# Attention scores computed four tiles at a time with stationary weights, two mask casts moved ahead of the values, and a diagonal correction moved to the last stage of a two-layer graph kernel

## The diff under test

Scores: for four tiles together `Wa` is the stationary operand and 512 columns move; the 16 x 512 results are copied to `ds_T` (16 x 4096), sent to DRAM from there and transposed back to `d_s`, 32 small transposes at the end. Loads of x come in eighths, with W behind the first two, and the statistics wait for each eighth. Values: both mask casts of an iteration stand ahead of its values. Third stage: the correction is gone from `products_out`, and one semaphore step with it; the last stage applies it to the loaded self part with two operations from `gh` and `gl`. Buffers are laid over others for the room (`stats`, `mv`, `ds_T`), and the pads of `parts` are set later.

```diff
@@ buffers
-        XT0 = 2 * FC + 1
+        XT0 = 2 * FC
         XQ = NT // 4
+        SB = 4
+            ds_T = parts[:].rearrange("p e h t v -> p (e h t v)").bitcast(F32)[0:2 * H, 0:N]
@@ sync: loads
-                    sp.dma_start(Wl, W.rearrange("(c p) f -> p c f", p=P)).then_inc(w_in, 16)
                     for b in range(4):
...
+                        dst = fused[:, 0:XQ, :] if b == 0 else XTb[:, (b - 1) * XQ:b * XQ, :]
+                        for i in range(2):
+                            ts, t0 = slice(i * XQ // 2, (i + 1) * XQ // 2), b * XQ + i * XQ // 2
+                            sp.dma_start(dst[:, ts, :], x[t0 * P:(t0 + XQ // 2) * P, :].rearrange("(t p) f -> p t f", p=P)
+                                         ).then_inc(x_in[2 * b + i], 16)
+                        if b == 0:
+                            sp.dma_start(Wl, W.rearrange("(c p) f -> p c f", p=P)).then_inc(w_in, 16)
                     for n in range(2 * MD + 2):
                         load_half(n)
-                    sp.wait_ge(sT_ready, 1)
-                    for b in range(NB):
-                        sp.dma_start(s_rows[b].rearrange("h (k p) -> k h p", p=P), s_T[b * KB:(b + 1) * KB]).then_inc(s_out, 16)
+                    sp.wait_ge(sT_ready, NT // SB)
+                    sp.dma_start(s_rows.rearrange("b h i -> h b i"), ds_T[H:2 * H, :].rearrange("h (b i) -> h b i", b=NB)).then_inc(s_out, 16)
@@ vector
-                        dve.wait_ge(x_in[b], 32 if b * XQ < XT0 < (b + 1) * XQ else 16)
                         for t in range(b * XQ, (b + 1) * XQ):
+                            if t % (XQ // 2) == 0:
+                                dve.wait_ge(x_in[t // (XQ // 2)], 16)
                             nc.vector.bn_stats(stats[:, t, :], xt(t)).then_inc(stats_done, 1)
...
+                    def scores_out(q):
+
+                        dve.wait_ge(sT_ps, q + 1)
+                        nc.vector.tensor_copy(ds_T[:, q * SB * P:(q + 1) * SB * P], PS[0:2 * H, B_S + q % 2, :]).then_inc(sT_ready, 1)
+
                     dve.wait_ge(ident_set, 6)
-                    for n in range(2 * MA + 2):
-                        cast(n)
-
-                    dve.wait_ge(ds_ps, NT)
+                    for q in range(NT // SB):
+                        if q == NT // SB - MA:
+                            cast(0)
+                            cast(1)
+                        scores_out(q)
+                        if q >= NT // SB - MA:
+                            u = q - (NT // SB - MA) + 1
+                            cast(2 * u)
+                            cast(2 * u + 1)
+
+                    dve.wait_ge(ds_ps, 1)
...
                         n = 2 * (MD + m + 1)
                         if n < 2 * NT:
                             cast(n)
+                            cast(n + 1)
                         for t in range(4 * m // 3, 4 * (m + 1) // 3):
                             value(t, 0)
                             value(t, 1)
...
-                        if n < 2 * NT:
-                            cast(n + 1)
@@ tensor
-                    def scores(t):
-                        pe.wait_ge(h0T_ready, t + 1)
+                    def scores(q):
+                        pe.wait_ge(h0T_ready, SB * (q + 1))
+                        if q >= 2:
+                            pe.wait_ge(sT_ready, q - 1)
+                        b, o = q // 2, q % 2 * SB
+                        rows = fused[:, o:o + SB, :] if b == 0 else XTb[:, (b - 1) * XQ + o:(b - 1) * XQ + o + SB, :]
                         for k in range(FC):
-                            last = nc.tensor.matmul(PS[:, B_DS, t * 2 * H:(t + 1) * 2 * H], xt(t)[:, k * P:(k + 1) * P], Wa[:, k, :],
-                                                    start=k == 0, stop=k == FC - 1, skip_group_check=True)
-                        last.then_inc(ds_ps, 1)
+                            last = nc.tensor.matmul(PS[0:2 * H, B_S + q % 2, :], Wa[:, k, :], rows[:, :, k * P:(k + 1) * P],
+                                                    start=k == 0, stop=k == FC - 1)
+                        last.then_inc(sT_ps, 1)
...
-                        scores(t)
+                        if t % SB == SB - 1:
+                            scores(t // SB)
...
+                    pe.wait_ge(sT_ready, NT // SB)
+                    for t in range(NT):
+                        last = nc.tensor.transpose(PS[:, B_DS, t * 2 * H:(t + 1) * 2 * H], ds_T[:, t * P:(t + 1) * P], identf[0:2 * H, 0:2 * H])
+                    last.then_inc(ds_ps, 1)
                     mask_tile(MA)
-                    pe.wait_ge(ds_ready, 1)
-                    for h in range(H):
-                        last = nc.tensor.transpose(PS[0:NT, B_T + h // 4, (h % 4) * P:(h % 4 + 1) * P], d_s[:, :, H + h], identf[:])
-                    last.then_inc(sT_ps, 1)
                     mask_tile(MA + 1)
                     mask_tile(MA + 2)
-                    pe.wait_ge(sT_ready, 1)
@@ third stage, vector
-                        dve.wait_ge(self_ready, 2 * t + 3)
                         dve.wait_ge(gh_ready, t + 1)
-                        nc.vector.scalar_tensor_tensor(out=sf[:, k % 2], in0=PS[:, 4 + k % 2, :], scalar=own[:, bass.ds(t, 1)],
-                                                       in1=sf[:, k % 2], op0=ALU.mult, op1=ALU.add).then_inc(self_ready, 1)
@@ third stage, tensor: products
                         pe.wait_ge(hT_ready, t + 3)
-                        pe.wait_ge(self_ready, 2 * t + 2)
+                        pe.wait_ge(self_ready, t + 1)
                         pe.wait_ge(gl_ready, t + 1)
@@ last stage, vector
                             dve.wait_ge(xs_ld[ti], (b + 1) * 16)
+                            for n, g_ in enumerate((gh, gl)):
+                                nc.vector.scalar_tensor_tensor(out=xs[:, ti, 1, :], in0=g_[:, bass.ds(t, 1)].rearrange("p o f -> p (o f)"),
+                                                               scalar=own[:, bass.ds(t, 1)], in1=xs[:, ti, 1, :],
+                                                               op0=ALU.mult, op1=ALU.add).then_inc(own_out, 1)
+                                dve.wait_ge(own_out, 2 * t + n + 1)
```

More of the change, by code:

```diff
@@ L85, in build @@
         rdeg = sb(whole, "rdeg", [P, NT], F32)
+        own = sb(whole, "own", [P, NT], F32)
         no_loop = sb(whole, "no_loop", [P, NT], F32)
@@ L129, in build @@
             nmr = sb(ctx, "nmr", [P, NT], F32)
-            stats = sb(ctx, "stats", [P, NT, 6], F32)
-            mv = sb(ctx, "mv", [P, NT, 2], F32)
-            ve, sd, tmp = (sb(ctx, n, [P, NT], F32) for n in ("ve", "sd", "tmp"))
+            stats = bias_row[:, 0:6 * NT].rearrange("p (t c) -> p t c", c=6)
+            mv = bias_row[:, 6 * NT:8 * NT].rearrange("p (t c) -> p t c", c=2)
+            ve, sd, tmp = (bias_row[:, (8 + i) * NT:(9 + i) * NT] for i in range(3))
             loops = sb(ctx, "loops", [P, NT], I32)
@@ L139, in build @@
             h0 = val[:, 0]
-            s_T = val[0:NT, 1].rearrange("t b (h p) -> t (b h) p", p=P)
+            ds_T = parts[:].rearrange("p e h t v -> p (e h t v)").bitcast(F32)[0:2 * H, 0:N]
             dc = ac_i[:, :, :, 0]
@@ L160, in slot @@
                 return ORDER[u // TI] * TI + u % TI
-            x_in = [sem(f"x_in{i}") for i in range(4)]
+            x_in = [sem(f"x_in{i}") for i in range(8)]
             adj_ld = [sem(f"adj_ld{i}") for i in range(3)]
@@ L169, in build @@
                                  "var_ready", "sd_ready", "norm_ready"))
-            h0_ready, h0T_ps, h0T_ready, ds_ps, ds_ready = (sem(n) for n in ("h0_ready", "h0T_ps", "h0T_ready", "ds_ps", "ds_ready"))
+            h0_ready, h0T_ps, h0T_ready, sT_ps, sT_ready, ds_ps, ds_ready = (
+                sem(n) for n in ("h0_ready", "h0T_ps", "h0T_ready", "sT_ps", "sT_ready", "ds_ps", "ds_ready"))
             cast_done, mask_ready, trans_done, stage_ready = (
                 sem(n) for n in ("cast_done", "mask_ready", "trans_done", "stage_ready"))
-            dmax_ready, dall_ready, small, exp_done, sT_ps, sT_ready, s_out, den_hi, den_lo = (
-                sem(n) for n in ("dmax_ready", "dall_ready", "small", "exp_done", "sT_ps", "sT_ready", "s_out", "den_hi", "den_lo"))
+            dmax_ready, dall_ready, small, exp_done, s_out, den_hi, den_lo = (
+                sem(n) for n in ("dmax_ready", "dall_ready", "small", "exp_done", "s_out", "den_hi", "den_lo"))
             pad_set, h_ps, val_ready, hi_ready, lo_ready = (sem(n) for n in ("pad_set", "h_ps", "val_ready", "hi_ready", "lo_ready"))
@@ L177, in build @@
                 sem(n) for n in ("b_in", "bc_in", "wide", "fused_ps", "fused_copied", "w_low"))
-            B_T, B_DS, B_WA, B_H, B_F = 4, 6, 7, 4, 6
+            B_T, B_S, B_DS, B_WA, B_H, B_F = 4, 6, 6, 7, 4, 6
             d_v = d_s[:, :, 0:H].rearrange("p t h -> p h t")
@@ L222, in _ @@
                                                 pattern=[[-1, P]], channel_multiplier=1).then_inc(ident_set, 1)
```

(19 more changed lines are left out.)

## The computation

```python
def gat(h, adj, W, a_src, a_dst):                 # layer 0, 8 heads of 64
    hw = (h @ W.T).reshape(n, 8, 64)
    e_src = einsum('nhd,hd->nh', hw, a_src); e_dst = einsum('nhd,hd->nh', hw, a_dst)
    e = leaky_relu(e_src[:, None, :] + e_dst[None, :, :], 0.2)
    e = where((adj + eye > 0)[:, :, None], e, -inf)
    return einsum('ijh,jhd->ihd', softmax(e, axis=1), hw).reshape(n, 512)

def sage(h, adj, W_self, b_self, W_nb, b_nb, W_comb, b_comb):   # layer 1
    mask = (adj > 0).astype(f32); deg = mask.sum(1, keepdims=True)
    agg = mask @ h / maximum(deg, 1)
    return relu(concatenate([h @ W_self + b_self, agg @ W_nb + b_nb], -1) @ W_comb + b_comb)

x = x + gat(relu(layernorm(x)), adj, ...)         # x: 4096 x 512 f32, adj: 4096 x 4096 int32
x = x + sage(relu(layernorm(x)), adj, ...)
```

## The kernel as it stood

| | |
|---|---|
| time, median of 3 (lowest to highest) | 2119.61 us (2118.55 to 2122.09) |
| profiled execution: its own time, its span | 2115.39 us, 2113.7 us |
| busy share of the span: PE, DVE, ACT | 90%, 60%, 56% |
| chain that ended last | TensorE in the last stage, from 1664.87 us, 444.61 us long |

### Its profile

One profiled execution on the slowest core, in us unless ns is written; L12 is line 12 of the kernel. 1 busy time (PEld: TensorE's weight loads), 2 busy tenths in 40 slices (PEclk: granted clock), 3 DMA queues, 4 the chain that ended last, 5 costly groups with the idle time before them and its releaser, 6 DMA issues. The chain is left out here.

```text
span 2113.7 us, 48797 instructions
## 1 busy us (share of the span) xinstructions
PE 1908.6 (90%) x21288; PEld 1458.3 (69%) x21288; DVE 1278.6 (60%) x1611; ACT 1190.1 (56%) x1508; POOL 43.0 (2%) x72
## 2 busy tenths in 40 slices
PE   5976777869999999999999999977888899999999
PEld 5954444449999999999999999973444344444444
DVE  5245555359999899999999899976663111101111
ACT  2664455459999899989999889954444100000000
POOL 0000000100000000000000000000000000000000
PEclk7578888989999999999999999998999999999999
DMA  6488778454333533334333333335432322222210
GB/s 239 160 302 299 294 269 293 154 238 134 104 109 101 167 109 105 104 128 146 107 106 91 99 106 108 94 137 198 159 114 80 115 100 97 87 99 99 99 60 20
DMA packets 101923, 297.45 MB, mean 141 GB/s; under 512 B 13953, under 2 KB 14209, under 8 KB 91585
## 3 DMA queue, kind: packets, MB, share of 16 engines
q1 hardware_dynamic: 76672, 231.89, 32.4%
q0 software_dynamic: 10192, 39.07, 5.3%
q10 hardware_dynamic: 14960, 25.19, 3.1%
HBM read 227.83 MB, written 68.29 MB: 140 GB/s over the span
## 5 line engine op out<-in xcount | busy, mean ns | idle before, releaser
L853 PE MATMUL PS<-vt,mp 128*128 128x130 f16 (+1 forms) x8192 | 939.6, 221 | 35.4 <-DVE mm L785 23.3
L855 PE MATMUL PS<-vt,mm 128*128 128x130 f16 (+1 forms) x8192 | 939.6, 221 | 0.0
L726 ACT ACTIVATE stp<-srow,bias_j 128x1024 fp8e4<-128x1024 f32 x768 | 805.6, 1143 | 93.1 <-DVE o_sb L822 80.2
L853 PEld LDWEIGHTS PS<-vt,mp 128*128 128x128 fp8e4 x8192 | 805.0, 98 | 38.5 <-issue 38.4
L855 PEld LDWEIGHTS PS<-vt,mm 128*128 128x128 fp8e4 x8192 | 805.2, 98 | 0.0
L779 DVE TENSOR_TENSOR mp<-stp,region 128x1024 int32<-128x1024 int32 x256 | 312.9, 1222 | 62.5 <-PE PS L855 28.2
L785 DVE TENSOR_TENSOR mm<-mp,region 128x1024 int32<-128x1024 int32 x256 | 311.5, 1217 | 0.0
L1178 DVE SCALAR_TENSOR_TENSOR fin<-PS,rdeg,xs 128x512 f32<-128x512 f32 x32 | 24.0, 750 | 401.4 <-PE PS L1164 401.4
L1110 PE MATMUL PS<-fused,h1T 128*128 128x512 f16 x768 | 174.0, 384 | 35.5 <-DVE sf L989 25.6
L1164 PE MATMUL PS<-gh,m1a 128*128 128x512 f16 x512 | 195.5, 382 | 4.5 <-DVEq L1171 4.5
L763 DVE TENSOR_SCALAR stp<-srow,negd_j 128x1024 uint8<-128x1024 f32 x256 | 191.1, 747 | 9.6 <-DMA srow<-s_rows_dram 9.6
(11 more groups left out here) (133 smaller groups left out, 1256.2 us busy)
## 6 DMA issues: line engine op xcount, KB each, us to landing
vt<-vals_dram SPq DMA_DIRECT2D x256, 272.0 KB, 2.8
adj_in<-in_adj_dram SPq DMA_DIRECT2D x64, 1024.0 KB, 7.0
vals_dram<-parts POOLq DMA_DIRECT2D x16, 1088.0 KB, 5.9
srow<-s_rows_dram SPq DMA_DIRECT2D x32, 512.0 KB, 4.4
xs<-x_self_dram POOLq DMA_DIRECT2D x32, 512.0 KB, 3.8
maskT_dram<-region ACTq DMA_DIRECT2D x4, 2048.0 KB, 13.0
maskT_dram<-region SPq DMA_DIRECT2D x4, 2048.0 KB, 18.7
attn_dram<-o_sb ACTq DMA_DIRECT2D x32, 256.0 KB, 2.0
```

What stands on the lines that cost most here:

```text
L726: last = nc.scalar.activation(stp[:, n % SRING, j, :].bitcast(FP8), srow[:, r % 2, :], ACT.Relu, bias=bias_j[:, h, t:t + 1], scale=BIG, sa ...
L853: nc.tensor.matmul(PS[:, k, 0:n], mp[:, g % RING, j, ks].bitcast(FP8), vt[:, t, 0:n], start=first, stop=not first, skip_group_check=True)
L855: last = nc.tensor.matmul(PS[:, k, VS:VS + n], mm[:, g % RING, j, ks].bitcast(FP8), vt[:, t, VS:VS + n], start=False, stop=True, skip_grou ...
```

## On the chip

The kernel now needs 4.3% less time.

| | before | after |
|---|---|---|
| time, median (lowest to highest), us | 2119.88 (2118.55 to 2122.09) | 2027.84 (2024.37 to 2031.56) |
| ratio to before, 95% interval | | 0.9565 [0.9545, 0.9585] |
| span of the profiled execution, us | 2113.7 | 2027.5 |

A forecast was written before the change was run, and what follows sets the result against it. TensorE was taken to set the pace in all three touched stretches, with the last stage's added correction free. Gains of 15 + 20 + 27 = 62 us gave 2057 us, range 2030 to 2085.

The forecast's parts named there:

- the two waits: TensorE idles 66.7 us behind VectorE's casts in masks and values, and 25.6 us behind the correction in layer-1 products.
- Two terms of the sum: Gains of 20 us in masks and values, 147 to 440 us, and 27 us in layer-1 products, about 1450 to 1664 us.
- the third, the scores: Score stretch, about 30 to 120 us: 64 passes of 512 columns, a higher clock and earlier statistics gain 15 us.
- Mask and value loop: 147 to 440 us: opening the circle of casts, values and products gains 20 us of 67 us TensorE idle time.
- the ceiling that I put on the gain: Masks and values: transfers at 280 to 310 GB/s, 319 at best, so adjacency loads take over after part of the gain.
- Third stage: Layer-1 products, about 1450 to 1664 us: nearly all 25.6 us behind the correction goes, some of ScalarE's 8.2; 27 us.
- Scores: About 30 to 120 us: product passes take 35 us at the higher clock, near 55 us at half; gain 15 us.
- the next limit: Score stretch: ScalarE's normalise, copy and staging work then limits the gain, taken as 15 us.
- Last stage: Aggregation, last 444.6 us, TensorE alone: the diagonal correction moved there runs in VectorE's idle time and costs nothing.
- The way to a slower end: Near 2125 us if score clock stays half, loads leave second stretch nothing, third-stage waits move to ScalarE; slower 0.02.

## Looking back

### Why the prediction missed its range, step by step

The prediction was 2057 us, 62 us less than before, within 2030 to 2085 us. Measured were 2027.84 us, 92 us less. The direction and the two waits were right. Two terms of the sum were taken too small and one too large; the third, the scores, hid part of the miss of the other two.

The main cause of the outcome is two waits that made TensorE stand still once a round. Opening the circle in the mask and value loop (both mask casts ahead of the values, nothing else, in the kernel before) took 54.2 us off, 2067.28 us. Loosening the wait in the third stage (nothing else, with the correction left where it was) took 41.7 us off, 2079.73 us. Their sum, 95.9 us, is a little more than the whole change gave.

**Mask and value loop: predicted 20 us, measured 43.5 us.** The mechanism was right: the second cast stood behind the values in VectorE's list, the values behind the product, and the next product behind that cast. The trace of the kernel before shows one turn (start us, us, then the idle time before):

```profile
258.14 3.70 PE L553 MATMUL PS<-WT,XTb 128*128 128x512 f32 x6
261.68 1.06 PE L545 MATMUL PS<-identb,mask 128*128 128x128 bf16 x16
261.88 0.69 DVE L377 TENSOR_TENSOR val<-PS,bp 128x512 f32<-128x512 f32 x1 [4.64 <-PE PS L553]
...
263.09 1.28 DVE L384 SCALAR_TENSOR_TENSOR parts<-parts,val 128x512 f16<-128x512 f16 x2
...
264.29 1.22 DVE L296 TENSOR_SCALAR mask<-adj_in 128x2048 bf16<-128x2048 int32 x1
...
265.62 1.07 PE L545 MATMUL PS<-identb,mask 128*128 128x128 bf16 x16 [2.88 <-DVEq L303]
```

TensorE transposes the first half at 261.68 us and then waits 2.88 us while VectorE values, corrects and only then casts the second half, which it could have cast during the 4.64 us in which it waited for the product. There are 24 such waits, nearly one for each of the loop's 24 rounds, and they made 66.7 us. The step that failed was the ceiling that I put on the gain: I took the 319 GB/s of the first 30 us as the best that transfers can do, and the 280 to 310 GB/s of the loop as nearly that. With adjacency loads cut to half their columns, the kernel before kept its loop at 266.2 us against 265.7 us, and its rate fell from 280 to 169 GB/s in one window: transfers had not limited it; each load waits for the cast that frees its buffer, so the rate was what the loop asked for. After the change the transfers ran at 374 to 401 GB/s from 180 to 260 us. They do set the pace now: the same cut in the changed kernel shortens the loop from 222.2 to 188.0 us. So a limit by transfers did take part of the 66.7 us, as foreseen, but it lay much further off. The trace of the kernel before already showed that 319 GB/s was no best. Its rate from 0 to 30 us, loads alone, in 40 slices:

```profile
GB/s 0 0 55 98 309 372 249 329 247 90 178 334 386 380 389 378 372 389 372 378 391 380 380 380 389 372 361 257 315 383 380 391 367 383 391 375 383 380 391 421
```

The mean of 319 GB/s holds the empty start and two dips; most slices from 9 us on show 372 to 391 GB/s.

On the ceiling the Trainium skill, "DMA: Bandwidth & Descriptors", section "Specifications", names about 358 GB/s as the limit of the HBM for each core and 435 GB/s as that of the fabric. The traces do not agree with the first figure as a ceiling for this core, which is alone at work: from 9 to 30 us, loads alone, the kernel before has a mean of 376 GB/s, and loads and stores together had 401 GB/s over 40 us after the change. There the measurement decides; both rates lie under the second figure.

**Third stage: predicted 27 us, measured 41.4 us.** The prediction read the wait rightly: the semaphore was raised twice a tile, and the count that TensorE asked for was one tile too far on, so that the products of a tile waited for the correction of the previous tile although they write into the other bank. With only that count put right, and the correction's 24.0 us left with VectorE, the stage fell from 230.7 to 191.4 us. With the correction gone but the wait put back on the previous tile, it rose from 189.3 to 207.4 us and the kernel to 2041.73 us. The failed step is the size: of the 35.5 us of idle time before the products I took the 25.6 us that the profile puts down to the correction and little more, expecting most of the 8.2 us behind ScalarE's copies to stay. All of it went, and 6 us more. One tile shows where these come from. The kernel before:

```profile
1521.25 0.61 PE L1098 MATMUL PS<-identh,h_parts 128*128 128x128 f16 x8
...
1521.45 0.69 DVE L985 SCALAR_TENSOR_TENSOR sf<-PS,fused 128x512 f32<-128x512 f32 x1 [1.61 <-PE PS L1110]
...
1522.18 0.75 DVE L989 SCALAR_TENSOR_TENSOR sf<-PS,own,sf 128x512 f32<-128x512 f32 x1
...
1522.99 5.35 PE L1110 MATMUL PS<-fused,h1T 128*128 128x512 f16 x24 [1.12 <-DVE sf L989]
```

And the kernel after:

```profile
1474.59 0.61 PE L1114 MATMUL PS<-identh,h_parts 128*128 128x128 f16 x8
...
1475.03 5.34 PE L1126 MATMUL PS<-fused,h1T 128*128 128x512 f16 x24
...
1480.21 0.61 PE L1114 MATMUL PS<-identh,h_parts 128*128 128x128 f16 x8
```

From the start of the transposes to the start of the products it took 1.74 us before and 0.44 us after. That is 1.30 us a tile, 42 us for 32 tiles, and this difference of two starts is the right term. The idle column has only 1.12 us for the same place: it counts from the end of the transposes, which is modelled (1521.25 + 0.61), while after the change the products start at 1475.03, 0.17 us ahead of the modelled end of theirs (1474.59 + 0.61).

**Scores: predicted 15 us, measured 2.5 us in the two traces.** The matmuls were sized well (35 us predicted, 36.5 us measured for 50.8 us before), and the clock rose from between 0.50 and 0.61 to between 0.72 and 1.00. The failed step is from TensorE's time to the path: the prediction named ScalarE as the next limit, but left 15 us in front of it. Before, TensorE was busy for 27.89 of 30 us and paced the stretch. Now its score matmuls come in blocks of 3.6 to 6.3 us, in which ScalarE has hardly anything to copy, and after a block TensorE waits for ScalarE. One turn in the kernel after:

```profile
86.23 4.88 PE L554 MATMUL PS<-XTb,Wa 128*16 128x512 f32 x8
91.04 1.96 PE L565 MATMUL PS<-identb,mask 128*128 128x128 bf16 x32
91.70 3.77 ACT L464 ACTIVATE region<-PS 128x1024 uint8<-128x1024 bf16 x4 [5.38 <-PE PS L565]
...
96.70 2.30 PE L544 MATMUL PS<-identf,val 128*128 128x128 f32 x8 [3.26 <-ACT val L448]
```

ScalarE is idle for 5.38 us over the block, then copies mask transposes for 3.77 us, and TensorE is idle for 3.26 us until the next normalised tile is there. Such waits make 18.7 us from the first block on. With the four matmuls spread over the next four tiles they fell to 5.0 us and the last tile transposes came 8.8 us earlier, but waits for mask casts came in instead (16.5 us up to 130 us, for 2.0 us), and the first product started only 5 us earlier. So the taking of turns is shown, and that removing it pays in the end is not. The 2.5 us are themselves uncertain by some us: the first product came at 144.8 to 151.9 us in three kernels with the old scores and at 144.4 and 141.6 us in two with the new ones; no pair of them gives 15 us. What little the scores gain is not seen in the total either: the two other parts alone give 95.9 us in sum, the whole change 92 us. The loop behind, now bound by transfers, did not end earlier for an earlier start: its last mask transpose came at 361.5 us with the old scores and only the casts moved, and at 366.6 and 362.4 us in two kernels with the new scores. That the transfers are what holds it there is an argument from these numbers; it was not tried by itself.

**Last stage: predicted free, and it is.** TensorE's piece of the chain that ended last took 444.6 us before and 443.9 us after, with 64 more VectorE operations beside it.

**The way to a slower end** asked for three things at once, and none came: the clock did not stay at half, the loads left a gain of 43.5 us in the loop, and no wait moved to ScalarE in the third stage.

### What to carry to other kernels

A transfer rate in a loop whose buffers come back late says what the loop asks for, not what the chip can give; halving the bytes before pricing a limit by transfers shows which it is (here 265.7 and 266.2 us). Where a wait closes a circle once a tile, price it as the difference between two starts times the number of tiles, and not by the idle time that the profile puts down to one engine. When one engine's work is made shorter but put into larger blocks, ask what its partner does during a block.

### What the runs showed of the hardware that was not expected

With the DMA engines busy nearly all the time the rate was not one number. The transfers of the kernel after, first from 0 to 30 us (GB/s in 40 slices, the whole window, and its busiest queues), then from 180 to 220 us:

```profile
GB/s 0 0 33 87 325 337 260 271 209 159 364 389 383 359 345 350 345 348 345 350 348 339 350 350 348 328 219 225 345 350 350 347 345 345 348 350 350 348 350 350
DMA packets 9029, 8.96 MB, mean 299 GB/s; under 512 B 4667, under 2 KB 4667, under 8 KB 9029
...
q1 hardware_dynamic: 4490, 8.93, 89.0%
q10 hardware_dynamic: 4475, 0.02, 10.7%
```

```profile
DMA packets 2231, 16.02 MB, mean 401 GB/s; under 512 B 178, under 2 KB 178, under 8 KB 891
...
q1 hardware_dynamic: 1232, 9.03, 57.2%
q10 hardware_dynamic: 252, 3.87, 22.6%
q0 software_dynamic: 745, 3.10, 19.7%
```

In the first window 4475 small packets took 10.7% of the engines' time for 0.02 MB and the first slices are empty, so that the mean of 299 GB/s understates even the loads, which settle at about 350. With loads and stores together the mean was 401 GB/s. The 319 GB/s from which I had taken a ceiling was such a mean of the first 30 us.

Stores are not needed to pass 350 GB/s. The kernel before loads the same x, in packets of about the same size, in quarters and not in eighths, and from 9 to 30 us its mean is 376 GB/s where the kernel after has 340. All eight traces fall so: 376 GB/s in the four kernels that load quarters, 340 in the four that load eighths. And from 30 to 36 us, when the first adjacency loads come in larger packets, still without stores, the kernel before reached 424 GB/s. So the loads of x came at a lower rate after the change; whether by their size or by the place of W among them no run tells.
